# Where the last expert's weights are split into high and low halves

### What does this kernel compute?

```python
x = x + attention(layernorm(x), ctx, ctx, abundance, ...)         # x: 2 x 1024 x 256
xf = layernorm(x).reshape(tokens, 256)
scores = softmax(xf @ gate_w.T)
_, sel = top_k(scores + expert_bias, 2)
order = argsort(sel.reshape(-1), stable=True)                     # rows grouped by expert
token_idx = order // 2
routed = xf[token_idx] * top_scores_sorted[:, None]
h = silu(routed @ w1[e]) * (routed @ w3[e])                       # e: the row's expert, hidden 704
out = x + zeros.at[token_idx].add(h @ w2[e])
```

### What does the change do?

The four pieces of the last expert are loaded after all steps of the attention. ScalarE makes their high halves in the expert tiles 0 to 3, one in each, after the high half of the tile's hidden rows; VectorE (not GpSimd) makes the low halves in the same tiles, at the end of the tile's work. TensorE begins the expert tiles after 28 pieces and waits for the last four from tile 5 on; the tiles 0 to 4 cannot belong to the last expert. So the first five tiles are unrolled on every engine, where it was three, and the loop has 15 rounds instead of 16.

```diff
+    LAST_FROM = (TOK * TOPK - TOK) // P
...
-        late = [[]] * T + [[0, 0], [1, 1], []]
...
-        late_step = [[add_piece(kind) for kind in kinds] for kinds in late]
+        for kind in (0, 1, 0, 1):
+            add_piece(kind)
...
+        HEAD = 5
+        assert HEAD <= LAST_FROM
...
-            for j in range(3):
+            for j in range(HEAD):
                 step(j, j % 2)
-            with eng.Fori(1, (J - 5) // 2) as v:
+            with eng.Fori(HEAD // 2, (J - 5) // 2) as v:
...
             for t in range(STEPS):
                 step(t)
+            for n in range(LATE, len(PIECES)):
+                load(n)
...
-                if t == T:
-                    pool.wait_ge(s["o_ps"], T - 1)
-                    piece_low(LATE)
-                if t == T + 1:
-                    pool.wait_ge(s["o_ps"], T)
-                    for n in range(LATE + 1, len(PIECES)):
-                        piece_low(n)
...
-                if late_step[t]:
-                    act.wait_ge(s["pt_ps"], 2 * (t - 1))
-                for n in (at_step[t] + late_step[t])[t == 0:1]:
+                for n in at_step[t][t == 0:1]:
                     piece_high(n)
-                if t == T + 1:
-                    for n in late_step[t][1:]:
-                        piece_high(n)
...
-                if t == T:
-                    piece_high(late_step[t][1])
...
                     act.activation(hid16[par][:, 0:F], sil[par], ACT.Copy).then_inc(s["h16_hi"], 1)
+                    if static and j < 4:
+                        piece_high(LATE + j)
...
                     dve.tensor_copy(y_sb[par], bk7[:, 0:D]).then_inc(s["y_ready"], 1)
+                if static and j < 4:
+                    n = LATE + j
+                    kind, buf = PIECES[n][2:]
+                    dve.wait_ge(s["whi"], n + 1)
+                    dve.tensor_tensor(w_lo[:, piece_columns(n)], stage[kind][buf][:, :], w_hi[:, piece_columns(n)],
+                                      ALU.subtract).then_inc(s["wlo_last"], 1)
...
-            pe.wait_ge(s["wlo"], len(PIECES))
+            pe.wait_ge(s["wlo"], LATE)
...
-                    w_at = pe.value_load(tile_off[0:1, col], min_val=0, max_val=(E - 1) * WE)
+                    w_at = pe.value_load(tile_off[0:1, col], min_val=0, max_val=(E - 2 if static and j < HEAD else E - 1) * WE)
+                    if not static:
+                        pe.wait_ge(s["wlo_last"], 4)
```

More of the change, by code:

```diff
@@ L240, in xattn_moe @@
             o_ps o_recip o_norm ot_ps ot_sb attn_ps x2_ready ln2_stats ln2_mv ln2_ve ln2_rstd ln2_shift xn2_ready
-            gate_mean gate_mid gate_hi gate_cols wog_ps wog_sb boT_sb bog_ps bog_sb irs gate_x logit_sb whi wlo
+            gate_mean gate_mid gate_hi gate_cols wog_ps wog_sb boT_sb bog_ps bog_sb irs gate_x logit_sb whi wlo wlo_last
             route exp_in exp_out silu_table scores_in selected prefix_ps oneh_ready slots_ps get_ready put_ready experts_ready
@@ L294, in xattn_moe @@
         LATE = len(PIECES)
-        late_step = [[add_piece(kind) for kind in kinds] for kinds in late]
-        assert len(at_step) == len(late_step) == STEPS
+        for kind in (0, 1, 0, 1):
+            add_piece(kind)
+        assert len(at_step) == STEPS and len(PIECES) == LATE + 4
         assert len({p[:3] for p in PIECES}) == len(PIECES) == 4 * E and {p[0] for p in PIECES[LATE:]} == {E - 1}
@@ L407, in step @@
                 if t + 2 < STEPS:
-                    for n in at_step[t + 2] + late_step[t + 2]:
+                    for n in at_step[t + 2]:
                         load(n)
@@ L580, in gather @@
                     pool.tensor_copy(get_now[par][:, :], idx_get[:, col]).then_inc(s["get_idx"], 1)
-                    pool.wait_ge(s["get_idx"], j - 5)
+                    pool.wait_ge(s["get_idx"], j - HEAD - 2)
                     carry(pool)
@@ L1468, in step @@
                     colp = slice(j - 2, j - 1) if static else bass.ds(j - 2, 1)
-                    w_before = pe.value_load(tile_off[0:1, colp], min_val=0, max_val=(E - 1) * WE)
+                    w_before = pe.value_load(tile_off[0:1, colp], min_val=0,
+                                             max_val=(E - 2 if static and j < HEAD + 2 else E - 1) * WE)
                     if static and j == J + 1:
```

### What did one profiled run look like?

One profiled execution on the slowest core, in us unless ns is written; L12 is line 12 of the kernel. 1 busy time (PEld: TensorE's weight loads), 2 busy tenths in 40 slices (PEclk: granted clock), 3 DMA queues, 4 the chain that ended last, 5 costly groups with the idle time before them and its releaser, 6 DMA issues.

```text
span 407.4 us, 9882 instructions
## 1 busy us (share of the span) xinstructions
PE 359.0 (88%) x2596; PEld 262.0 (64%) x2597; DVE 246.6 (61%) x642; ACT 194.6 (48%) x333; POOL 236.2 (58%) x288
## 2 busy tenths in 40 slices
PE   3696998998998867888999999999999999999960
PEld 2584887877776533356667776677766677777750
DVE  3868776777675698554556555655555655555520
ACT  4557887887779620143243433343433434433320
POOL 7446987785879930323446656566565566564341
PEclk9867998989899998899999999999999999999996
DMA  7915788796897610047677877776887778888520
GB/s 216 351 41 137 203 233 210 201 228 148 222 226 245 214 30 4 27 104 122 124 126 128 146 138 132 132 131 122 145 141 131 130 128 143 142 137 132 85 29 0
DMA packets 119347, 57.90 MB, mean 142 GB/s; under 512 B 96050, under 2 KB 113980, under 8 KB 119324
## 3 DMA queue, kind: packets, MB, share of 16 engines
q1 hardware_dynamic: 111232, 47.73, 50.6%
q0 software_dynamic: 7488, 9.48, 16.2%
q10 hardware_dynamic: 604, 0.41, 0.4%
HBM read 26.78 MB, written 9.37 MB: 89 GB/s over the span
## 4 chain that ended last, share of the span: by engine, by line
PE 71%; DVE 13%; DMA 5%; issue 4%; ACT 3%; POOL 1%; SPq 1%; POOLq 1%; ACTq 0%; DVEq 0%
PE sc L1461 12%; PE sc L1463 11%; PE sc L1462 11%; PE bank L1354 7%; PE bank L1486 6%; PE bank L1489 6%; PE bank L1488 5%; PE bank L1391 3%; DMA arena<-in_x 2%; PE bank L1371 2%; PE ptps L1405 2%; DVE o_sb L1029 2%; DMA out<-xn,put_now 1%; DMA arena<-arena 1%; ACT w_hi L644 1%
## 5 line engine op out<-in xcount | busy, mean ns | idle before, releaser
L616 POOL DMA_INDIRECT out<-xn,put_now x39 | 62.3, 1597 | 71.4 <-issue 49.4
L1461 PE MATMUL sc<-w_hi,arena 128*128 x312 | 97.8, 314 | 4.0 <-issue 1.8
L817 ACT ACTIVATE arena<-sc,slot_score 128x352 f32<-128x352 f32 x78 | 43.1, 553 | 115.0 <-PE sc L1463 113.9
L1463 PE MATMUL sc<-w_lo,arena 128*128 x312 | 97.6, 313 | 0.0
L1462 PE MATMUL sc<-w_hi,arena 128*128 x312 | 97.5, 313 | 0.0
L1172 DVE SCALAR_TENSOR_TENSOR arena<-sc,slot_score,arena 128x352 f32<-128x352 f32 x78 | 45.5, 583 | 83.8 <-ACT arena L817 82.5
L524 POOL TENSOR_TENSOR w_lo<-stage_w,w_hi 128x1408 f16<-128x1408 f32 (+1 forms) x32 | 71.9, 2257 | 13.4 <-ACT w_hi L644 13.0
L1486 PE MATMUL bank<-w_hi,arena 128*128 x234 | 63.9, 273 | 3.7 <-DVE xn L1185 1.8
L1489 PE MATMUL bank<-w_lo,arena 128*128 x234 | 61.7, 273 | 0.0
L1488 PE MATMUL bank<-w_hi,arena 128*128 x195 | 53.2, 273 | 0.0
L586 POOL DMA_INDIRECT arena<-table,get_now x32 | 35.3, 1104 | 25.8 <-POOL get_now L580 25.8
(11 more groups left out here) (211 smaller groups left out, 598.6 us busy)
## 6 DMA issues: line engine op xcount, KB each, us to landing
stage_w<-in_L_ffn_w SPq DMA_DIRECT2D x16, 704.0 KB, 5.1
stage_w<-in_L_ffn_w SPq DMA_DIRECT2D x8, 384.0 KB, 3.9
stage_w<-in_L_ffn_w SPq DMA_DIRECT2D x8, 256.0 KB, 4.3
out<-arena SPq DMA_DIRECT2D x16, 128.0 KB, 2.2
table<-xn SPq DMA_DIRECT2D x16, 128.0 KB, 2.7
arena<-in_x SPq DMA_DIRECT2D x2, 768.0 KB, 9.3
stage_w<-in_L_ffn_w SPq DMA_DIRECT2D x16, 64.0 KB, 4.2
arena<-arena SPq DMA_TRANSPOSE x52, 5.4
```

The source lines that it names most:

```text
L616: pool.indirect_dma_start(out=rows_out, out_offset=bass.IndirectOffsetOnAxis(ap=put_now[par][:, 0:1], axis=0), in_=y_sb[par], in_offset=No ...
L817: act.activation(sil[par].rearrange("p (c n) -> p c n", c=2)[:, c, :], h1_ps[:, c, :], ACT.Silu, scale=slot_score[par][:, 0:1]).then_inc(s ...
L1461: pe.matmul(ps[:, c, :], gT[par][:, k, :], w_hi[:, cols], start=k == 0, stop=False)
L1463: ins = pe.matmul(ps[:, c, :], gT[par][:, k, :], w_lo[:, cols], start=False, stop=k == KD - 1)
```

### How fast was the old version?

| | before |
|---|---|
| median of 3 runs | 405.69 us (403.79 to 411.69) |
| the profiled execution, its own time | 409.16 us |
| its span in the profile | 407.4 us |
| mean granted TensorE clock | 0.949 of full |
| busy, share of the span | PE 88%, DVE 61%, POOL 58%, ACT 48% |
| high halves, line 644 | 32 on ScalarE, mean 1103 ns |
| low halves, line 524 | 32 on GpSimd, mean 2257 ns |

### What did the forecast say?

The prediction took a serial chain of routing scores and ranks on VectorE to set the end where the work leaves, and TensorE the pace from the fourth tile. Sum: 405.7 - 4.4 + 0.9 = 402.2 us, range 398.5 to 406.0.

### Faster or slower?

New time over old: 0.988, so faster.

| | before | after |
|---|---|---|
| median of 22 runs, us | 405.98 | 402.71 |
| lowest to highest, us | 401.61 to 411.69 | 397.11 to 408.87 |
| the profiled execution: time, span, us | 409.16, 407.4 | 404.74, 403.0 |
| mean granted TensorE clock | 0.949 | 0.956 |
| busy, share of the span | PE 88%, DVE 61%, POOL 58%, ACT 48% | PE 89%, DVE 61%, POOL 56%, ACT 48% |

The ratio after to before is 0.988, 95% interval 0.984 to 0.991: 405.98 x 0.0123 = 5.0 us faster, between 3.7 and 6.3 us. Some executions of either kernel fall into a slower state with a lower granted clock; the ratio leaves them out, while the medians are of all runs and lie 3.3 us apart.

A forecast was written before the change was run, and what follows sets the result against it.

The forecast's parts named there:

- 4.4 us of contention: Routing steps on VectorE at the attention's end: excess from contention with GpSimd, 1.74 + 1.32 + 1.32 us, should all go.
- the last token tile's logits: They queue behind the routing steps on VectorE and were to come earlier by the whole excess, 4.4 us.
- The added steps: Four subtractions on VectorE: 1.65 us for 1,408 columns, 0.90 us for 768, 5.1 us together.
- The first tiles charge 0.9 us: First expert tiles: moved conversions do not quite hide in tile 0; as these tiles wait for transposes anyway, 0.9 us charged.
- The delay of tile 1's first multiply: VectorE after tile 0: this multiply follows the added subtraction at once and moves about 2 us.
- From the fourth tile on the added work hides: Expert tiles: TensorE sets the pace and VectorE idles about half of each tile, so added work hides there.
- The slower case: TensorE waits in all four tiles for both conversions in series: 5.1 us more, 410.8 us; slower by over 2%: 0.05.
- 402.2 us in sum: Whole kernel: 405.7 - 4.4 + 0.9 = 402.2 us, range 398.5 to 406.0; within 2%: 0.84.

### Why was the prediction right in the main and wrong in some terms?

The main cause of the gain is that VectorE's routing steps no longer wait for GpSimd. Three VectorE steps with two inputs in SBUF had started while GpSimd was subtracting; they took 2.02, 1.60 and 2.41 us where steps of their shapes take 0.28, 0.28 and 1.09 us. They set the end of the attention's last tile and the start of the routing. With GpSimd's subtractions gone from there, they take those short times, and the stretch from the last normalisation to the last selection fell from 13.28 to 8.88 us. When three GpSimd subtractions of the old sizes were put back into the changed kernel, the steps took 1.83, 1.59 and 2.41 us again, the stretch 13.08 us, and the kernel was as fast as before (ratio 0.998, 0.994 to 1.002).

Point by point:

- *4.4 us of contention goes, the last token tile's logits come as much earlier, and the sum takes all of it off.* Right up to the last selection: 13.28 - 8.88 = 4.4 us, and 4.2 us against a second profile of the kernel before. The logits step came 3.78 us after the last normalisation in place of 8.18 us, 4.4 us earlier; with GpSimd's part moved and ScalarE's left in its old place, it had to wait 0.28 us. At the first expert matmul 3.8 to 4.0 us were left. The forecast had nothing for that: the 22 matmuls without a use that TensorE runs ahead of the expert tiles to keep its clock up took 6.77 us in place of 6.13 us, more of them at the lower clock, and the first tile's transposes came behind them.
- *The added steps cost 1.65 and 0.90 us on VectorE.* Right within 0.05 us: 1.61 to 1.63 and 0.94 to 0.95 us.
- *The first tiles charge 0.9 us for them.* The size is about right and the reason is not. Without the conversions in the tiles (and without the last expert's weights) the way from the first expert matmul to the output of tile 4 took 38.54 us, with them 40.16 us: 1.6 us; counted from the last selection, as the first matmul came 0.8 us later without them, 60.31 and 61.13 us: 0.8 us. The delay of tile 1's first multiply was forecast at about 2 us and was 1.87 us; TensorE waited 2.12 us for it ahead of tile 2, where it had waited 1.07 us for a transfer before. But as far as the runs show, that delay is not what the first tiles paid for. What was not forecast is that the clock fell behind that wait: about eleven matmuls of tile 2 ran at the lower level, 0.295 us apart in place of 0.149 us. With the same work in the tiles, the same wait and the clock up (the kernel with GpSimd's subtractions put back) the way took 38.99 us, 1.2 us less, and with five tiles unrolled and no work moved 39.20 us. So where the clock stayed up the moved work cost nothing that can be seen; two profiles of the unchanged kernel differ by 0.17 us in this stretch. Why the clock fell in one kernel and not in the other stays open.
- *From the fourth tile on the added work hides and nothing else changes.* The first half holds: behind that one wait TensorE waits for none of the moved work. The second half missed a cost: five tiles unrolled ahead of the loop, where it was three, made each later tile take 5.62 to 5.63 us in place of 5.587 us. The unrolling alone, with all conversions in their old places, did the same (5.623 us), and taking TensorE's added wait out of the loop did not undo it (5.631 us). From the output of tile 4 to the last that is 1.1 to 1.4 us, against 0.6 to 0.8 us that the unrolling saves in the first five.
- *The slower case, TensorE waiting in all four tiles for both conversions.* It did not come: TensorE waited for the moved work before one tile, once, 2.12 us.
- *402.2 us in sum, 3.5 us less than before.* The median was 402.71 us and the ratio says 5.0 us less, 3.7 to 6.3 us, so the forecast gain is just under that interval. That the median came so near is in part luck: the loop and the 22 matmuls named above took time that the forecast did not have, and the timed runs gained time that the stages do not show.

One thing stays open. Between the last normalisation and the last output copy the traces give 258.5 and 259.0 us for the kernel before and 256.6 us for the kernel after, a gain of 2.0 to 2.5 us, and the attention ahead of it shows no stage that the change shortened (its last two tiles take 5.40 and 5.90 us in both). The timed gain is larger than the stages of single executions add up to. Executions of one kernel differ by up to 12 us, and a higher granted clock goes with the shorter ones (0.947 at 408.87 us, 0.974 at 397.11 us, the kernel after). So part of the timed gain can be set apart, as an estimate: straight lines of time against mean granted clock, through the 22 runs of the kernel after and through 42 runs of the kernel before that were made beside the experiments, give 402.9 and 406.0 us at a clock of 0.96, 3.1 us at equal clock; single runs lie 1.1 and 1.3 us off these lines. The means of the two sets differ by 4.8 us, with mean clocks of 0.961 and 0.956, so the rest goes with the clock. Whether the change raises the clock, or the runs happened to get it, was not settled.

### What carries over to other kernels?

Compare the duration of a VectorE step with a neighbour of the same shape: a wait for GpSimd lies inside the step, counts as busy, and shows in no list of waits. Keep GpSimd's long SBUF work away from a serial VectorE chain, even where GpSimd itself is never waited for, and move it to a stretch where VectorE has idle time that nothing waits on. Where a change needs more unrolled tiles or lets TensorE stand idle for a moment, price the loop and the clock as well: here the slower loop and the fallen clock took back 1.1 to 1.4 and 1.2 us of 4.4 us.

### What did the hardware show that was not expected?

- VectorE steps with two SBUF inputs lost to GpSimd three times in a row: two ended 0.12 and 0.13 us after the end of a GpSimd instruction, the third, 1.09 us long, 0.95 us after it. An earlier step of this kind (the 112-column multiply of the logits, line 976 of the kernel before) shows it too: in one profile of the kernel before it took 0.43 us, with a GpSimd subtraction still running for 0.30 us after its start, and in the other 0.25 us, with the subtraction just over. The one-input steps right ahead of the three (a reduction of 0.26 us and a reciprocal of 0.24 us), which ran while the first subtraction did, took the same time with GpSimd idle.
- A wait of 2.1 to 2.8 us on TensorE ahead of tile 2 was followed by the lower clock level in three kernels with the short routing stretch of 8.9 to 9.1 us (the kernel after, the one in which TensorE waits for the last halves once ahead of the loop, and the one in which only the low halves move) and by the full clock in the two with the long stretch of 13.1 us and such a wait (the one with GpSimd's subtractions put back, and the one with nothing but five tiles unrolled). What tells them apart was not tested.
- More unrolled tiles ahead of a loop made each round of the loop slower, by about 0.04 us a tile; why was not found.
